# Loads issued inside the back-transform's block, sign logic over all split rows at once, partial sums of the eigenvectors by ScalarE

### What does this kernel compute?

```python
def gnn(features, A, W1, b1, W2, b2):
    deg = sum(A, axis=0) + sum(A, axis=1) - diagonal(A)
    d = where(deg > 0, rsqrt(deg), 0.0)
    L_norm = d[:, None] * (diag(deg) - A) * d[None, :]
    _, U = eigh(L_norm)
    agg = einsum('mn,bnd->bmd', U.T, features)
    out = relu(agg @ W1 + b1) @ W2 + b2
    return einsum('nm,bmd->bnd', U, out)

x = x + gnn(layernorm(x), adj, ...)
x = x + ffn(layernorm(x), ...)      # gelu, a softmax over 8 experts, the expert of the largest weight
return x
```

### Which lines change?

The block of loads goes away, and SyncE issues the same loads in the block of the back-transform. In the eigenvector stage the sums of the squares and of the indicator up to each split row move to ScalarE, as activations with an accumulated output, with two buffers for the indicator and the squares; the sum over all 512 columns is accumulated by the instruction that squares; the addition of lambda is folded into the instruction before it. The sign logic works on all split rows in one instruction per step where it can. The tile PT is laid over a part of W.

```diff
@@ -1011,7 +1011,9 @@
         erev = M.sb("erev", [P, N])
         tilt = M.sb("tilt", [P, N])
         gam = M.sb("gam", [P, N])
-        ind = M.sb("ind", [P, N])
+        inds, dropped = G.scales, G.t1_b
+        squares = M.sb("squares", [P, 2, N])
+        squares_s, sums_s = M.sem("squares_ready"), M.sem("sums_done")
         co = M.sb("co", [P, N])
         part = M.sb("part", [P, N])
         low = M.sb("low", [P, 1])
@@ -1019,6 +1021,12 @@
         inside = M.sb("inside", [P, len(CUTS), NC])
         norms = M.sb("norms", [P, len(CUTS) + 1, NC])
         s = M.sb("s", [P, 24, NC])
+        SPOTS = CUTS + (3 * CUTS[-1] // 2,)
+        beside = M.sb("beside", [P, len(SPOTS), 3])
+        yy = M.sb("yy", [P, len(SPOTS), NC, 2])
+        joints = M.sb("joints", [P, len(SPOTS), NC])
+        bases = M.sb("bases", [P, len(SPOTS), NC])
+        defls = M.sb("defls", [P, len(CUTS), NC])
         lmax = M.ps("lmax", [P, NC + 1])
         W = G.wy
         rt = M.sb("rt", [P, 3, NC])
@@ -1027,7 +1035,7 @@
         gram, VT = W[:, :, 0:P], G.A
         TT = M.sb("TT", [P, NC, P])
         Pw = M.sb("Pw", [P, NC, P])
-        PT = M.sb("PT", [P, NC, P])
+        PT = W[:, :, P:2 * P]
         big = M.ps("big", [P, NC, N])
         pa, pb, pc = M.ps("pa", [P, NC, P]), M.ps("pb", [P, NC, P]), M.ps("pc", [P, NC, P])
         tau_in, tau_col, tau_root, tau_newton, rooted2 = (M.sem(n) for n in
@@ -1124,6 +1132,17 @@
             for b in range(NC):
                 nc.scalar.copy(W[:, b, b * P:N], big[:, b, b * P:N]).then_inc(w_copied_s, 1)
             act.wait_ge(w_copied_s, NC)
+            for g in range(NC):
+                act.wait_ge(squares_s, g + 1)
+                if g:
+                    act.wait_ge(sums_s, 2 * len(CUTS) * g)
+                first = 0
+                for i, cut in enumerate(CUTS):
+                    nc.scalar.activation(dropped[:, first:first + cut], squares[:, g % 2, 0:cut], ACT.Copy,
+                                         accum_out=norms[:, i, g:g + 1]).then_inc(sums_s, 1)
+                    nc.scalar.activation(G.r_b[:, first:first + cut], inds[:, g % 2, 0:cut], ACT.Copy,
+                                         accum_out=inside[:, i, g:g + 1]).then_inc(sums_s, 1)
+                    first += cut
             act.wait_ge(total_s, 1)
             nc.scalar.activation(inv, total, ACT.Sqrt).then_inc(root_s, 1)
 
@@ -1205,13 +1224,16 @@
             o.then(v.tensor_scalar(tilt[:], G.colnum[:], 1e-6, 1.0, ALU.mult, ALU.add))
             for g in range(NC):
 
-                o.then(v.tensor_tensor(gam[:], Q[:, :, g], Q[:, ::-1, NC + g], ALU.add))
+                ind, square = inds[:, g % 2, :], squares[:, g % 2, :]
+                if g >= 2:
+                    dve.wait_ge(sums_s, 2 * len(CUTS) * (g - 1))
+                o.then(v.scalar_tensor_tensor(gam[:], Q[:, :, g], G.lam[:, g:g + 1], Q[:, ::-1, NC + g],
+                                              ALU.add, ALU.add))
                 o.then(v.tensor_tensor(gam[:], gam[:], G.d_b[:], ALU.subtract))
-                o.then(v.tensor_scalar(gam[:], gam[:], G.lam[:, g:g + 1], None, ALU.add))
                 o.then(v.scalar_tensor_tensor(gam[:], gam[:], -1.0, gam[:], ALU.mult, ALU.max))
                 o.then(v.tensor_tensor(gam[:], gam[:], tilt[:], ALU.mult))
                 o.then(v.tensor_reduce(low[:], gam[:], axis=AX, op=ALU.min))
-                o.then(v.tensor_scalar(ind[:], gam[:], low[:], None, ALU.is_equal))
+                o.then(v.tensor_scalar(ind, gam[:], low[:], None, ALU.is_equal))
 
                 o.then(v.scalar_tensor_tensor(co[:], R[:, N:0:-1, g], 1e18, neb[:], ALU.min, ALU.mult))
                 o.then(v.tensor_tensor_scan(part[:], co[:], ind[:, ::-1], 0.0, ALU.mult, ALU.add))
@@ -1220,12 +1242,12 @@
                 o.then(v.scalar_tensor_tensor(co[:, 1:N], R[:, N - 1:0:-1, NC + g], 1e18, nef[:, 1:N],
                                               ALU.min, ALU.mult))
                 y = YT[:, g, :]
-                o.then(v.tensor_tensor_scan(y, co[:], ind[:], 0.0, ALU.mult, ALU.add))
+                o.then(v.tensor_tensor_scan(y, co[:], ind, 0.0, ALU.mult, ALU.add))
                 o.then(v.tensor_tensor(y, y, part[:, ::-1], ALU.add))
-                o.then(v.tensor_tensor(y, y, ind[:], ALU.subtract))
-                o.then(v.tensor_tensor(part[:], y, y, ALU.mult))
-                for i, cut in enumerate(CUTS + (N,)):
-                    o.then(v.reduce_sum(norms[:, i, g:g + 1], part[:, 0:cut], AX))
+                o.then(v.tensor_tensor(y, y, ind, ALU.subtract))
+                o.then(v.scalar_tensor_tensor(square, y, 1.0, y, ALU.mult, ALU.mult,
+                                              accum_out=norms[:, len(CUTS), g:g + 1]))
+                dve.sem_inc(squares_s, 1)
                 for i, cut in enumerate(CUTS):
 
                     lane = NC * (1 + len(CUTS) - i) + g
@@ -1234,11 +1256,11 @@
                                                   nef[:, 1:cut], ALU.min, ALU.mult))
                     o.then(v.tensor_tensor_scan(gam[:, 0:cut], co[:, 0:cut], ind[:, 0:cut], 0.0, ALU.mult, ALU.add))
                     o.then(v.tensor_copy(tail[:, i, g:g + 1], gam[:, cut - 1:cut]))
-                    o.then(v.reduce_sum(inside[:, i, g:g + 1], ind[:, 0:cut], AX))
             o.then(v.tensor_copy(total, norms[:, len(CUTS), :]))
             dve.sem_inc(total_s, 1)
             dve.wait_ge(root_s, 1)
             dve.wait_ge(max_s, 1)
+            dve.wait_ge(sums_s, 2 * len(CUTS) * NC)
             root, tmp, tol, sg = s[:, 3, :], s[:, 4, :], s[:, 5, :], s[:, 6, :]
             o.then(v.tensor_copy(root, inv))
             o.then(v.reciprocal(inv, root))
@@ -1250,75 +1272,66 @@
                 o.then(v.tensor_scalar(YT[:, g, :], YT[:, g, :], inv[:, g:g + 1], None, ALU.mult))
             iv2 = s[:, 7, :]
             o.then(v.tensor_tensor(iv2, inv, inv, ALU.mult))
-            for i in range(len(CUTS) + 1):
-                o.then(v.tensor_tensor(norms[:, i, :], norms[:, i, :], iv2, ALU.mult))
+            o.then(v.tensor_tensor(norms[:], norms[:], iv2.unsqueeze(1).broadcast_to([P, len(CUTS) + 1, NC]), ALU.mult))
             o.then(v.tensor_copy(tol, lmax[:, NC - 1:NC].broadcast_to([P, NC])))
             o.then(v.tensor_scalar(tol, tol, 8 * EPS, None, ALU.mult))
 
             o.then(v.tensor_scalar(sg, YT[:, :, 0], 0.0, 2.0, ALU.is_ge, ALU.mult))
             o.then(v.tensor_scalar(sg, sg, -1.0, None, ALU.add))
             o.then(v.tensor_scalar(sg, sg, lmax[:, NC:NC + 1], None, ALU.mult))
-            se, ae, yl, yr, cc, base_sign, z, defl = (s[:, i, :] for i in range(8, 16))
             t_a, t_b, near, right, nr = (s[:, i, :] for i in range(16, 21))
-
...
-            for i, cut in enumerate(CUTS):
-                if cut == CUTS[-1]:
-                    joint(3 * cut // 2, right)
-                    sign_of(right, right)
-                    o.then(v.tensor_scalar(right, right, -1.0, None, ALU.mult))
-                joint(cut, cc)
-                sign_of(base_sign, cc)
-                o.then(v.tensor_scalar(base_sign, base_sign, -1.0, None, ALU.mult))
-                if cut == CUTS[-1]:
-
+            spots, cuts = [P, len(SPOTS), NC], [P, len(CUTS), NC]
+
+            for i, at in enumerate(SPOTS):
+                o.plain(v.tensor_copy(beside[:, i, 0:1], G.e_b[:, at - 1:at]))
+                o.plain(v.tensor_copy(yy[:, i], YT[:, :, at - 1:at + 1]))
+            o.settle()
+            e_at, se, ae = (beside[:, :, i] for i in range(3))
+            o.plain(v.tensor_scalar(se, e_at, 0.0, 2.0, ALU.is_ge, ALU.mult))
+            o.then(v.scalar_tensor_tensor(ae, e_at, -1.0, e_at, ALU.mult, ALU.max))
+            o.then(v.tensor_scalar(se, se, -1.0, None, ALU.add))
+            o.then(v.tensor_tensor(joints[:], yy[:, :, :, 1], se.unsqueeze(2).broadcast_to(spots), ALU.mult))
+            o.then(v.tensor_tensor(joints[:], joints[:], yy[:, :, :, 0], ALU.add))
+            o.then(v.tensor_scalar(bases[:], joints[:], 0.0, -2.0, ALU.is_ge, ALU.mult))
+            o.then(v.tensor_scalar(bases[:], bases[:], 1.0, None, ALU.add))
+            o.then(v.scalar_tensor_tensor(defls[:], tail[:], -1.0, tail[:], ALU.mult, ALU.max))
+            o.then(v.tensor_tensor(defls[:], defls[:], inv.unsqueeze(1).broadcast_to(cuts), ALU.mult))
+            o.then(v.scalar_tensor_tensor(defls[:], defls[:], 2.0 ** 0.5,
+                                          ae[:, 0:len(CUTS)].unsqueeze(2).broadcast_to(cuts), ALU.mult, ALU.mult))
+            o.then(v.tensor_tensor(defls[:], defls[:], tol.unsqueeze(1).broadcast_to(cuts), ALU.is_le))
+            o.then(v.scalar_tensor_tensor(defls[:], inside[:], 0.5, defls[:], ALU.is_gt, ALU.mult))
+
+            for i in range(len(CUTS)):
+                base, defl = bases[:, i, :], defls[:, i, :]
+                if i == len(CUTS) - 1:
+                    yl, cc = yy[:, i, :, 0], joints[:, i, :]
```

(47 more changed lines are left out.)

### What does the profiler show before the change?

One profiled execution on the slowest core, in us unless ns is written; L12 is line 12 of the kernel. 1 busy time (PEld: TensorE's weight loads), 2 busy tenths in 40 slices (PEclk: granted clock), 3 DMA queues, 4 the chain that ended last, 5 costly groups with the idle time before them and its releaser, 6 DMA issues. The chain is left out here.

```text
span 5062.3 us, 79789 instructions
## 1 busy us (share of the span) xinstructions
PE 3537.9 (70%) x20204; PEld 1778.7 (35%) x20204; DVE 3726.9 (74%) x17126; ACT 2507.2 (50%) x9471; POOL 1451.3 (29%) x4927
## 2 busy tenths in 40 slices
PE   7899999889988888878877434323240004999999
PEld 4455454444443433333333211101130002445554
DVE  6777787777777777776777788888888895545444
ACT  4666566666666666665666564666630000122121
POOL 0777777777777777000000000000000000000000
PEclk9999899999989999998899766666675557999999
DMA  0000000000000000000000000000000002000000
GB/s 9 2 2 2 1 2 2 1 1 2 1 1 1 1 1 1 1 1 1 1 1 1 1 0 1 0 0 0 0 1 0 0 0 54 0 5 9 7 7 9
DMA packets 17669, 16.81 MB, mean 3 GB/s; under 512 B 1880, under 2 KB 14560, under 8 KB 17248
## 3 DMA queue, kind: packets, MB, share of 16 engines
q1 hardware_dynamic: 17248, 12.02, 0.9%
HBM read 7.83 MB, written 4.19 MB: 2 GB/s over the span
## 5 line engine op out<-in xcount | busy, mean ns | idle before, releaser
L282 PE MATMUL h_trailing<-h_zeros 128*128 128x512 bf16 x4118 | 1169.7, 398 | 0.0
L282 PEld LDWEIGHTS h_trailing<-h_zeros 128*128 128x128 bf16 x4118 | 431.2, 126 | 204.6 <-issue 33.9
L847 PE MATMUL ev_pairs<-ev_sgn,ev_ident_bf 128*128 128x480 bf16 x256 | 125.6, 491 | 538.5 <-ACT ev_sgn L814 538.5
L1133 POOL TENSOR_SCALAR vec_upper<-colnum,rownum 128x128 f32<-128x128 f32 x1 | 0.6, 616 | 1701.8 <-SPq L1000 1701.8
L1603 PE MATMUL ffn_pE<-fWd,ffn_hT 128*128 128x512 f32 x1024 | 487.4, 630 | 0.8 <-ACT ffn_hT L1660 0.8
L327 PE MATMUL h_prow<-A,h_vp 128*32 128x256 f32 (+1 forms) x4336 | 449.2, 382 | 33.6 <-DVE A L499 11.0
L350 PE MATMUL h_dve_bank<-h_sel,h_rows 128*128 128x1 f32 x2552 | 390.1, 250 | 4.7 <-ACT h_rows L402 4.6
L697 POOL TENSOR_TENSOR leaf_qi<-leaf_q,leaf_minus 1x2 f32<-1x2 f32 x540 | 376.8, 698 | 42.2
L880 DVE SCALAR_TENSOR_TENSOR ev_H<-ev_H,ev_ne2s,ev_t 128x120 f32<-128x120 f32 x992 | 341.2, 344 | 35.4
L350 PEld LDWEIGHTS h_dve_bank<-h_sel,h_rows 128*128 128x128 f32 x2552 | 353.7, 195 | 24.0 <-issue 10.1
L802 ACT ACTIVATE ev_H<-ev_shift,ev_dk 128x120 f32<-128x120 f32 x1024 | 302.1, 384 | 59.4 <-DVEq L870 59.4
(11 more groups left out here) (505 smaller groups left out, 8166.7 us busy)
## 6 DMA issues: line engine op xcount, KB each, us to landing
out_y<-X SPq DMA_DIRECT2D x16, 256.0 KB, 2.3
fWd<-in_L_ffn_Wd SPq DMA_DIRECT2D x8, 256.0 KB
A<-in_adj SPq DMA_DIRECT2D x1, 1024.0 KB, 5.2
fW<-in_L_ffn_W SPq DMA_DIRECT2D x1, 256.0 KB
gW<-in_L_gnn_W SPq DMA_DIRECT2D x2, 64.0 KB
X<-in_x SPq DMA_DIRECT2D x4, 0.5 KB, 9.9
gb<-in_L_gnn_b SPq DMA_DIRECT2D x1, 64.0 KB
gb<-in_L_gnn_b SPq DMA_DIRECT2D x1, 0.5 KB
```

The costliest lines, as they stand in the source:

```text
L282: nc.tensor.matmul(spare[:, 0:n], zeros[:, 0:P], zeros[:, 0:n], start=True, stop=True)
L847: nc.tensor.matmul(out, ident_bf[:], rows(at + 1), start=True, stop=False)
```

### How fast was the old version?

| what | value |
|---|---|
| median of three runs | 5074.14 us |
| the profiled execution, its own time | 5064.1 us |
| its span in the trace | 5062.3 us |
| VectorE busy | 3726.9 us, 74% of the span |
| TensorE busy | 3537.9 us, 70% |
| ScalarE busy | 2507.2 us, 50% |
| DMA queues, all kinds | 16.81 MB |
| ScalarE's copies of up to 256 columns (L402), mean | 330 ns |
| VectorE's scaling of the eigenvectors by their sign (L1318) to the graph layer's first reduction (L1396) | 4205.1 to 4265.2 us |

### What did the forecast say?

One engine was taken to work at a time around the change, so cuts come off the end: 22 + 15 + 13 = 50 us from 5074 gives 5024. The profiled execution would give 5014; predicted 5022 us, within 5008 to 5042.

### Did it help?

The kernel now needs 1.1% less time.

| | kernel before | kernel after |
|---|---|---|
| median of 20 runs each | 5101.31 us (5035.22 to 5137.4) | 5028.43 us (4999.33 to 5072.4) |
| ratio after / before | | 0.989, 95% interval 0.9858 to 0.9923 |
| the profiled execution, its own time and span | 5064.1, 5062.3 us | 5010.3, 5008.5 us |

The kernel is faster, by 1.1%. The medians lie 73 us apart, the ratio makes 56 us of 5074 us (it leaves disturbed runs out, the medians don't), and the two profiled spans differ by 53.8 us. The runs of either kernel scatter over 70 to 100 us, so the question is which of these is the change.

What follows compares the result with a forecast made beforehand.

Steps and rivals of the forecast that it cites:

- Loads: Between the last eigenvector scaling and the first transpose: moving the load issues into the back-transform frees about 23 us.
- contention: In the back-transform, transfers now running beside it were to take back perhaps 2 us of the gain.
- the back-transform outlasts the transfers: Back-transform lasts longer than the transfers' 27 us, so they should be done before the graph layer asks for them.
- Sums: Eigenvector stage: 24 reductions of squares, 20 of the indicator and four lambda passes leave VectorE, 16 us with gaps.
- the last group: Last column group of the eigenvector stage: ScalarE's sums may expose 1 us before the root.
- The accumulation in the squaring: VectorE's squaring in the eigenvector stage also accumulates the full sum; priced at nothing.
- Signs: Sign logic after the root: some 117 dependent steps become about 56 at 0.20 us, six norm scalings one; 13 us.
- The sum: Total gain in the eigenvector stage and load block: 22 + 15 + 13 = 50 us.
- the base: Whole kernel: the time before was taken as 5074 us, from which 50 us were subtracted.
- That transfers and back-transform exclude each other: Back-transform: both wait on memory or instructions; with costly ScalarE sums about 5075 us; chances 0.06 within 0.5%, 0.02 slower.
- sums on ScalarE cost near 2 us each: Eigenvector sums: VectorE waits for ScalarE every group; with transfers excluded about 5075 us; chances 0.06 within 0.5%, 0.02 slower.
- the forecast had 3.5: ScalarE's ten sums per column group: about 0.35 us an operation, 3.5 us, hidden behind the next group.

### Why the time fell by 54 us, and what of the prediction held

The main cause: three stretches in which one engine worked and all others waited for it became shorter, and nothing behind them took the time back. In the traces the norms and sums went from 82.7 to 67.0 us, the root and sign logic from 29.2 to 14.4, and the stretch from the last scaling of the eigenvectors to the first transpose of the back-transform from 25.6 to 2.5: 53.6 us of the 53.8 that the spans differ by. Putting one part back at a time returned 15.7, 14.7 and 23.3 us, each in its own stretch. So the effects add up. The largest is the block of loads, which are now issued while TensorE and VectorE work on the back-transform; the sums run on ScalarE beside VectorE, and the sign logic has 66 VectorE instructions fewer.

**Loads, forecast 23 us less perhaps 2 for contention, 22 in the sum: 23.1.** The block of issues went whole; the mis-sized part is the contention, of which the traces show 0.1 us. At the same mean granted clock of 0.95 the back-transform took 32.3 us with the transfers beside it (in the run with the sign logic put back) and 32.2 us with the loads put back into a block of their own; the 33.3 us of the kernel after go with a lower clock, 0.91. That the back-transform outlasts the transfers was right as well: they end 7 us before the graph layer reads them. Why the issues took 22.6 us in their own block was not tried. The trace suggests that the transfers paced them: the DMA engines moved about 290 GB/s for nearly all of the stretch and stopped less than 4 us after the last issue. The Trainium skill, page "DMA: Bandwidth & Descriptors", section "Specifications", gives an HBM limit of about 358 GB/s per core. The 290 held here stays under it; single slices of 0.7 us in the trace after show up to 369, so no run here shows the limit at work.

**Sums, forecast 16 us less 1 for the last group: 15.7.** The removed reductions and passes were 14.9 us of busy time, and the forecast added 0.03 us for each gap. Two terms were mis-sized. The accumulation in the squaring was priced at nothing and costs 0.12 us in each of the four groups (the next instruction starts 0.85 us after the squaring in place of 0.73). The last group was priced at 1 us and exposes nothing: ScalarE's ten sums end before VectorE's own work on that group does, and ScalarE then waits 2.3 us for the total.

**Signs, forecast 13 us: 14.8.** The count of steps times 0.20 us was right (66 steps, 13.2 us). The sum left out what the twelve copies without a wait gain: they start 0.08 us apart in place of 0.20, another 1.5 us. That a step costs nearly the same for 4 columns and for 24 is what makes the batching pay: 161 to 164 ns against 178 to 184 for most of them. The Trainium skill, page "VectorE: DVE Perf Modes", section "The TRN2 errata — SBUF-src ops pay a fixed extra latency per instruction", has a time of (N+151)/0.96 ns for adding two fp32 tensors of N columns, measured there at 512 and 2048. The estimates from it for N = 4 and 24 are 161 and 182 ns, and this trace agrees (161 to 164, and 182 to 184 ns).

**The sum, 50 us, and the predicted 5022 us: the step that failed is the base.** The mechanism was right and the sum 4 us low (53.8 in the traces). But it was taken from 5074 us, a median of three runs, as the time before, and the range from 5008 to 5042 allowed for errors of the terms and hardly for the scatter of the runs. Twenty runs of the kernel before had a median of 5101.31 us, 27 above that base; less the 53.8 us that the change is worth, this is 5047 us, above the range. That the measured median of 5028.43 us fell inside is luck: the 73 us between the two medians are 19 more than the change is worth. The same kernel before had medians of 5101, 5092, 5078 and 5074 us in four sets of runs, and the kernel after 5028 and 5017; its single runs spread from 4999 to 5072. Timed again, the two kernels differed by 56.5 us. The scatter arises ahead of the changed code. In seven traces the recurrences of the eigenvectors begin at 3710 to 3772 us, whichever kernel it is, and the tridiagonalisation's last filler matmul, code that nobody touched, starts at 2834 to 2896 us; between the two there are 875.5 to 876.1 us in every trace. The span goes with the mean granted clock, by -32 us per +0.01 over 26 runs of the kernel after; what in the tridiagonalisation makes the clock differ from run to run stays open.

**The rivals.** That transfers and back-transform exclude each other, and that sums on ScalarE cost near 2 us each, was given little chance. Both are refuted: by the back-transform's 32.3 and 32.2 us with and without the transfers, and by ten sums taking 2.8 us from the first start (4105.37 us) to the last end; the forecast had 3.5.

### What carries over to other kernels?

Look for stretches in which one engine works alone and ask of each what the others wait for: a block that only issues loads is the cheapest to remove, because its work needs nothing but a place beside other work that is at least as long. In a chain of small dependent steps (here up to 24 columns) count the steps and not the columns. Where a long unchanged stage scatters by more than the change is worth, compare stretches of traces that begin at one instruction and end at another, and total times only over many runs or at equal granted clock.

### What did the runs show of the hardware?

The back-transform's length goes with TensorE's clock and not with the transfers beside it. TensorE had been idle for 389 to 444 us (granted clock 0.50, the lower of its two levels) when it began. In the kernel before, the clock rose, fell and rose again within the first 13 us of the stage: two matmuls of 512 columns took 1.86 us, the next two 1.12, four more 3.35, and four after those 1.98.

```profile
4234.16 1.86 PE L1342 MATMUL bt_pz<-A,V 128*128 128x512 f32 x2
4236.86 1.12 PE L1347 MATMUL bt_big<-bt_Z,wy 128*128 128x512 f32 x2 [0.84 <-DVE bt_Z L1363]
4238.76 3.35 PE L1342 MATMUL bt_pz<-A,V 128*128 128x512 f32 x4 [0.78 <-DVE A L1368]
4242.95 1.98 PE L1347 MATMUL bt_big<-bt_Z,wy 128*128 128x512 f32 x4 [0.84 <-DVE bt_Z L1363]
```

The granted clock (the figure before the last two) was 1.00 ahead of the fall, a stretch in which TensorE worked 1.38 of 3 us and waited for VectorE in between, and 0.50 behind it:

```profile
4236.00:4239.00 3.00, 1.38 (x4) 0.54 (x4) 1.44 (x2) 0.00 (x0) 0.00 (x0) 1.00 0.00 0
4240.00:4242.00 2.00, 2.00 (x3) 0.34 (x1) 0.00 (x0) 0.00 (x0) 0.00 (x0) 0.50 0.00 0
```

With the loads put back alone, the first pair of the same work, 3.3 us into the stage, already ran fast, and the clock did not fall behind a wait as long:

```profile
4248.18 1.02 PE L1355 MATMUL bt_pz<-A,V 128*128 128x512 f32 x2
...
4251.96 1.99 PE L1355 MATMUL bt_pz<-A,V 128*128 128x512 f32 x4 [0.78 <-DVE A L1381]
```

The mean granted clock of the stage was 0.88 and 0.95, its length 34.5 and 32.2 us, and TensorE's busy time 26.5 and 24.1 us; the rest is 8.0 and 8.1 us. The kernel before, run again, took 34.5 us at 0.88 once more, and none of the five traces of other kernels did. The moved loads are not the reason, since the 32.2 us are of a kernel that has them in a block of their own; what decides when the clock rises and falls was not tried.

A wait behind an instruction has a price of its own on VectorE. In the sign logic a step of 4 columns that waits for the one before it starts 0.20 us after it, while the copies of 1 and 8 columns that don't wait start 0.08 us apart (4164.97 to 4165.92 us for twelve of them, in the kernel after).
